# Last batch's cross attention: 64-row bf16 stacks in place of fp32 32-row tiles, with a new step order

### What does this kernel compute?

```python
x = x + attn(layernorm(x), Wq, bq, Wk, bk, Wv, bv, Wp, bp)      # causal
x = x + xattn(layernorm(x), ctx, ctx, mask, Wq, Wk, Wv, Wo)     # below
x = x + ffn(layernorm(x), gate_W, gate_b, expert_W, expert_b)

def xattn(query, key, value, mask, Wq, Wk, Wv, Wo):             # H = 16
    q, k, v = split(query @ Wq.T), split(key @ Wk.T), split(value @ Wv.T)
    scores = einsum('bhqd,bhkd->bhqk', q, k) / sqrt(8)
    attn = softmax(where(mask, -1e9, scores), axis=-1)
    return merge(einsum('bhqk,bhkd->bhqd', attn, v)) @ Wo.T

def ffn(x, gate_W, gate_b, expert_W, expert_b):                 # E = 8, K = 2
    p = softmax(maximum(x @ gate_W + gate_b, 1e-4))
    w = maximum(p, 0.1)
    comb = where(in_top_2(p), w / sum_of_the_two(w), 0)
    return einsum('bsef,bse->bsf', einsum('bsd,edf->bsef', x, expert_W) + expert_b, comb) / 2
```

### What does the change do?

The last batch's cross attention takes the same steps as the other three; the tiled steps, their constants, their two weight loads and their tiles in SBUF are gone. The planner's table of costs, its latencies, the limits on steps in flight (`AHEAD`) and the tie break (`ORDER`) have other values, so that all steps of all batches are ordered anew. The diff, cut to its core:

```diff
 TILE = 32
-SPARE = (16, 16, 0, 0)
-KEYS_OF = (1, 1, 0, 0)
 TILED_PEAKS = ((0, 0),)
-TILED_CROSS = B - 1
 
...
-    "split_peaks": (0, (("dve", 0.85, 0.1),)), "turn_peaks": (0.22, (("act", 0.5, 0.1), ("act", 1.5, 2.7))),
-    "split_xpeaks": (0, (("dve", 0.85, 0.1),)), "turn_xpeaks": (0.22, (("act", 0.5, 0.1), ("act", 1.5, 2.7))),
+    "split_peaks": (0, (("dve", 0.85, 0.1),)), "turn_peaks": (0.22, (("act", 0.5, 0.1), ("act", 1.25, 1.2))),
+    "split_xpeaks": (0, (("dve", 0.85, 0.1),)), "turn_xpeaks": (0.22, (("act", 0.5, 0.1), ("act", 1.25, 1.2))),
     "take_mix": (0, (ACT_COPY,)), "mix": (0.43, (("dve", 0.62, 0.1),)),
     "turn_mix": (0.43, (ACT_COPY,)), "add_attention": (0.87, (("dve", 0.75, 0.13),)),
     "xvalues": (0.86, (ACT_COPY,)), "xmix": (0.43, (("dve", 0.62, 0.1),)),
-    "project_xt": (0.86, (("act", 0.66, 0.13),) * 4), "tile_xpeak": (0.67, (("dve", 0.41, 0.1),)),
-    "turn_tile_xpeaks": (0.43, (DVE_COPY,)), "tile_xscores": (0.95, (ACT_COPY,)),
     "gate": (0.25, (("dve", 0.75, 0.1), ("act", 0.25, 0.1))), "choose": (0, (("dve", 4.6, 0.1),)),
     "turn_gate": (0.07, (("act", 0.22, 0.1),)), "expert_bias": (0.25, (DVE_COPY,)), "expert": (0.86, (DVE_COPY,)),
     "sum_experts": (0, (("pool", 2.9, 0.1),)),
     "context_keys": (0.52, (("dve", 1.6, 0.1), ("act", 0.35, 0.1), ("pool", 0.8, 0.1))),
     "split_context": (0, (("act", 0.35, 0.1), ("pool", 0.8, 0.1))),
-    "context_values": (0.22, (("act", 0.2, 0.1),)), "context_tile": (0.14, (("dve", 1.2, 0.1),)), "store": (0, ())}
-LATENCY, HOP, SWITCH, ISSUE, LAND = 0.22, 0.05, 0.0, 1.06, 2.7
-WINDOW, BUSY, COLD, FILLER, FILL = 3.413, 1.6, 0.5, 0.216, 0.7
-WARM = 1
+    "context_values": (0.22, (("act", 0.2, 0.1),)), "store": (0, ())}
+LATENCY, HOP, SWITCH, ISSUE, LAND = 0.22, 0.05, 0, 0.645, 1.9
+WINDOW, BUSY, COLD, FILLER, FILL = 3.413, 1.5, 0.5, 0.216, 1.0
 DRAIN, FORCE, CHILL = 0.09, 0, 0
-BIAS = (0.0, 0.0, 0.0, 0.0, 0.0, 0.2, 0.0, 0.0)
-AHEAD = {'peak': 3, 'tile_peak': 3, 'xpeak': 2, 'tile_xpeak': 1, 'scores': 2, 'xscores': 5, 'tile_xscores': 3, 'expert': 6}
-
-ORDER = ('scores', 'cross', 'scale', 'peaks', 'prepare', 'attend', 'context', 'experts')
+BIAS = (0.0, 0.0, 0.0, 0.0, 0.0, 0.0, 0.0, 0.0)
+AHEAD = {'peak': 4, 'tile_peak': 5, 'xpeak': 4, 'scores': 3, 'xscores': 4, 'expert': 2}
+
+ORDER = ('cross', 'context', 'scale', 'peaks', 'experts', 'prepare', 'scores', 'attend')
 
 
 def cost(step):
...
     if kind == "tile_peak":
-        return (1.2, 0.9, 1.1)[k[1]], (("dve", (0.56, 0.47, 0.61)[k[1]], 0.1),)
+        return (1.9, 1.3, 1.4)[k[1]], (("dve", (0.56, 0.47, 0.61)[k[1]], 0.1),)
...
-        if b == TILED_CROSS:
-            c["scale"] += [("project_xt", b, 0)]
-            for g in range(GROUPS):
-                c["scale"] += [("tile_xpeak", b, (g, j)) for j in range(4)] + [("turn_tile_xpeaks", b, g)]
-        else:
-            c["scale"] += [("project_xq", b, 0), ("split_xq", b, 0)] + [("xpeak", b, u) for u in range(len(XPEAKS))]
-            c["scale"] += [("split_xpeaks", b, 0), ("turn_xpeaks", b, 0)]
-        scores = "tile_xscores" if b == TILED_CROSS else "xscores"
-        c["cross"] += [(scores, b, h) for h in range(XPROBS)]
+        c["scale"] += [("project_xq", b, 0), ("split_xq", b, 0)] + [("xpeak", b, u) for u in range(len(XPEAKS))]
+        c["scale"] += [("split_xpeaks", b, 0), ("turn_xpeaks", b, 0)]
+        c["cross"] += [("xscores", b, h) for h in range(XPROBS)]
         for g in range(GROUPS):
-            c["cross"] += [("xvalues", b, g)] + [(scores, b, h) for h in (4 * g + 6, 4 * g + 7) if h < H]
-            c["cross"] += [("xmix", b, g)] + [(scores, b, h) for h in (4 * g + 8, 4 * g + 9) if h < H]
+            c["cross"] += [("xvalues", b, g)] + [("xscores", b, h) for h in (4 * g + 6, 4 * g + 7) if h < H]
+            c["cross"] += [("xmix", b, g)] + [("xscores", b, h) for h in (4 * g + 8, 4 * g + 9) if h < H]
         c["cross"] += [("turn_mix", b, 1), ("add_attention", b, 1)]
         c["experts"] += norm(b, 2) + [("gate", b, 0), ("choose", b, 0)] + [("expert", b, u) for u in range(3)]
         c["experts"] += [("turn_gate", b, 0), ("expert_bias", b, 0), ("sum_experts", b, 0)]
@@ -177,10 +160,6 @@
             c["experts"] += [("expert", b, u)] + [("sum_experts", b, u // 2)] * (u % 2)
...
-         "project_xt": lambda: [("turn_x", b, 1), values_of(4 * b + 3)],
          "xpeak": lambda: [("stacked", b, "x"), ("stacked", -1, "x")],
          "split_xpeaks": lambda: [("xpeak", b, len(XPEAKS) - 1)],
          "turn_xpeaks": lambda: [("split_xpeaks", b, 0)],
-         "tile_xpeak": lambda: [("context_tile", 0, 0), ("queries", b, k[0])],
-         "turn_tile_xpeaks": lambda: [("tile_xpeak", b, (k, 3))],
          "xscores": lambda: [("turn_xpeaks", b, 0)] + xvalues_before(b, k),
-         "tile_xscores": lambda: [("turn_tile_xpeaks", b, k // 4)] + xvalues_before(b, k),
-         "xvalues": lambda: [xscores(b, 4 * k + 3), ("context_values", b, 0)],
+         "xvalues": lambda: [("xscores", b, 4 * k + 3), ("context_values", b, 0)],
          "xmix": lambda: [("xvalues", b, k)] + [("turn_mix", b - 1, 1)] * (k == 0 and b > 0),
          "gate": lambda: [("turn_x", b, 2)],
          "choose": lambda: [("gate", b, 0)],
@@ -330,7 +305,7 @@
                 spare_banks = [i for i in range(BANKS) if bank_free[i] <= quiet]
                 if count > 0 and spare_banks:
...
-                    steps += [("warm", len(steps), (i, bank_uses[i], count))] * WARM
+                    steps.append(("warm", len(steps), (i, bank_uses[i], count)))
...
-                elif kind == "project_xt":
-                    wait_full(act, step)
-                    for i in range(GROUPS):
-                        ac.activation(xq_t[:, i], bank_of(step), ACT.Identity,
-                                      bias=lanes[:, SPARE[i] + 1:SPARE[i] + 2], scale=own[:, i:i + 1]
-                                      ).then_inc(xq_ready if i < 3 else taken_of(step), 1)
...
-                elif kind == "context_tile":
-                    last = slice(S2 * TILED_CROSS, S2 * TILED_CROSS + S2)
-                    link(ve.tensor_scalar(own_xkeys[:], spare, -1.0, 1.0, ALU.mult, ALU.add))
-                    link(ve.tensor_tensor(own_xkeys[:], own_xkeys[:], spare_mask, ALU.subtract))
-                    wait_full(dve, step)
-                    link(ve.tensor_tensor(xk_all[:], bank_of(step)[:, 0:S2], keep[:, last], ALU.mult))
-                    for v in range(2):
-                        r = 16 * v
-                        link(ve.tensor_scalar(xk_t[:, v], xk_all[:], own_xkeys[:, v:v + 1], lanes[:, r:r + 1],
-                                              ALU.mult, ALU.add))
-                        done = ve.scalar_tensor_tensor(out=xk_t[:, v], in0=neg_b[:, last], scalar=lanes[:, r + 1:r + 2],
-                                                       in1=xk_t[:, v], op0=ALU.mult, op1=ALU.add)
-                        if v:
-                            done.then_inc(taken_of(step), 1)
...
                     ve.tensor_copy(part[1], left).then_inc(done, 1)
-                elif kind == "tile_xpeak":
-                    grp, j = k
-                    if grp == 0 and j == 0:
-                        dve.wait_ge(xpeaks_cleared, 1)
-                    wait_full(dve, step)
-                    c = TILE * j + SPARE[grp]
-                    ve.tensor_reduce(tile_xpeaks[:, grp, :, c], bank_of(step)[:, 0:T * S2].rearrange("p (t k) -> p t k", t=T),
-                                     X_AXIS, ALU.max, negate=True).then_inc(taken_of(step), 1)
-                elif kind == "turn_tile_xpeaks":
-                    wait_full(dve, step)
-                    ve.tensor_tensor(xq_t[:, k], xq_t[:, k], bank_of(step), ALU.add).then_inc(taken_of(step), 1)
                 elif kind in ("mix", "xmix"):
...
-                elif kind == "tile_xpeak":
-                    grp, j = k
-                    if j == 0:
-                        if grp == 0:
-                            wait_taken(pe, ("context_tile", 0, 0))
-                        if grp < 3:
-                            pe.wait_ge(xq_ready, grp + 1)
-                        else:
-                            wait_taken(pe, ("project_xt", b, 0))
-                    bank_free(step)
-                    for t in range(T):
-                        last = te.matmul(bank_of(step)[:, S2 * t:S2 * t + S2], lane(xq_t, j)[:, grp, 128 * t:128 * t + 128],
-                                         lane(xk_t, j)[:, KEYS_OF[grp]], start=True, stop=True)
-                    last.then_inc(full_of(step), 1)
...
-                elif kind == "tile_xscores":
-                    grp, j = divmod(k, 4)
-                    if j == 0:
-                        wait_taken(pe, ("turn_tile_xpeaks", b, grp))
-                    bank_free(step)
-                    te.matmul(bank_of(step)[0:S2], lane(xk_t, j)[:, KEYS_OF[grp]], lane(xq_t, j)[:, grp],
-                              start=True, stop=True).then_inc(full_of(step), 1)
```

(45 more changed lines are left out.)

### What did one profiled run look like?

How to read it: one execution, slowest core, us unless ns; L and a number is a source line. 1 busy time by engine, 2 the same in 40 slices (tenths; PEclk the granted TensorE clock), 3 DMA queues, 4 the chain that set the end, 5 groups by cost and what they waited for, 6 DMA issues and landing times.

```text
span 367.0 us, 6956 instructions
## 1 busy us (share of the span) xinstructions
PE 330.3 (90%) x2574; PEld 171.6 (47%) x2583; DVE 250.1 (68%) x667; ACT 184.6 (50%) x348; POOL 133.5 (36%) x200
## 2 busy tenths in 40 slices
PE   8997969999899999998889989998898999996692
PEld 3574524344344553454533444452567566342340
DVE  6598896889779986699996817785223221645376
ACT  4721856768677579875657676527602302220000
POOL 4352642326543162333225764258100000038233
PEclk9998999999999999999999999999655555599587
DMA  4850530002330033030000040000000000000000
GB/s 105 219 136 16 138 97 4 0 4 74 103 88 2 4 98 81 4 86 5 0 5 2 2 115 2 2 4 3 29 1 0 2 0 2 0 1 0 29 2 29
DMA packets 19310, 13.68 MB, mean 37 GB/s; under 512 B 2636, under 2 KB 19276, under 8 KB 19276
## 3 DMA queue, kind: packets, MB, share of 16 engines
q1 hardware_dynamic: 19008, 13.00, 13.4%
q10 hardware_dynamic: 268, 0.23, 0.2%
HBM read 2.71 MB, written 1.05 MB: 10 GB/s over the span
## 4 chain that ended last, share of the span: by engine, by line
PE 55%; DVE 31%; ACT 6%; issue 4%; POOL 3%; ACTq 1%; DVEq 0%; POOLq 0%
DVE peaks L971 13%; PE banks L1128 7%; PE banks L1268 7%; PE banks L1371 6%; PE banks L1317 5%; PE banks L1342 5%; PE banks L1120 4%; PE banks L1333 3%; PE banks L1116 3%; DVE peaks L978 3%; PE banks L1236 3%; PE banks L1301 3%; DVE xpeaks L984 2%; DVE normed L947 2%; PE banks L1240 2%
## 5 line engine op out<-in xcount | busy, mean ns | idle before, releaser
L857 ACT ACTIVATE probs<-banks 128x512 f32<-128x512 f32 x160 | 88.2, 604 | 43.9 <-PE banks L1301 38.1
L971 DVE TENSOR_REDUCE peaks<-banks 128x1 f32<-128x384 f32 (+3 forms) x154 | 89.2, 633 | 16.5 <-PE banks L1240 16.4
L740 POOL TENSOR_SCALAR_AFFINE_SELECT probs<-probs 128x512 f32<-128x512 f32 (+1 forms) x80 | 44.1, 551 | 93.5 <-ACT probs L857 93.5
L751 POOL TENSOR_TENSOR yw<-yw 128x512 f32<-128x512 f32 (+2 forms) x42 | 35.0, 834 | 65.7 <-issue 39.9
L863 ACT ACTIVATE xprobs<-banks 77x512 f32<-77x512 f32 x64 | 34.1, 601 | 30.6 <-PE banks L1333 22.4
L1317 PE MATMUL banks<-probs,v_s 128*9 128x256 f32 (+3 forms) x512 | 43.3, 434 | 0.9 <-POOL probs L740 0.4
L1301 PE MATMUL banks<-q_stack,k_stack 64*128 64x384 bf16 (+3 forms) x256 | 39.3, 300 | 4.3 <-DVE xk_t L925 1.3
L1240 PE MATMUL banks<-k_stack,q_stack 62*128 62x256 bf16 (+3 forms) x224 | 41.5, 296 | 0.0
L1236 PE MATMUL banks<-causal_slot,pick_slot 64*128 64x128 bf16 (+2 forms) x308 | 38.2, 244 | 1.6 <-DVE peaks L971 0.9
L1371 PE MATMUL banks<-expert_w_s,normed_t 128*128 128x512 f32 x64 | 34.4, 650 | 1.4 <-DVE yw L1086 1.2
L1268 PEld LDWEIGHTS banks<-xk_t,probs 32*128 32x128 f32 x128 | 26.4, 306 | 9.2 <-issue 4.2
(11 more groups left out here) (176 smaller groups left out, 495.7 us busy)
## 6 DMA issues: line engine op xcount, KB each, us to landing
q_stack<-parts_q SPq DMA_DIRECT2D x24, 128.0 KB, 2.5
k_stack<-parts_k SPq DMA_DIRECT2D x24, 128.0 KB, 2.5
xq_stack<-parts_x SPq DMA_DIRECT2D x18, 128.0 KB, 2.5
state<-in_x SPq DMA_DIRECT2D x4, 256.0 KB, 4.8
out<-state SPq DMA_DIRECT2D x4, 256.0 KB, 2.3
expert_w_s<-in_expert_w SPq DMA_DIRECT2D x1, 512.0 KB, 5.0
xk_stack<-parts_x SPq DMA_DIRECT2D x6, 77.0 KB
q_stack<-peaks_t ACTq DMA_DIRECT2D x16, 8.0 KB
```

The lines of the kernel that those rows point to most:

```text
L740: gp.affine_select(out=v, in_=v, compare_op=ALU.is_ge, fill=0.0, base=0, pattern=pattern, channel_multiplier=-1).then_inc(causal_done, 1)
L751: link(gp.tensor_tensor(y[:, 0:n], y[:, 0:n], y[:, n:2 * n], ALU.add))
L857: ac.activation(probs[:, grp % 2, u, :], bank_of(step), ACT.Exp, scale=SCALE).then_inc(taken_of(step), 1)
L971: ve.tensor_reduce(peaks[:, f, t, heads[0]:heads[0] + n, s], bank_of(step)[:, 0:n * width].rearrange("p (h k) -> p h k", h=n), X_AXIS, ALU ...
```

### How long did it take before?

| | |
|---|---|
| time, median of 2 runs | 371.16 us (370.53 to 371.79) |
| profiled execution | 368.77 us, span 367.0 us |
| PE busy | 330.3 us, 90% of the span |
| DVE busy | 250.1 us, 68% |
| ACT busy | 184.6 us, 50% |
| POOL busy | 133.5 us, 36% |
| granted TensorE clock, mean | 0.886 |

### Faster or slower?

The kernel now needs 11.4% less time.

The kernel takes 329.61 us (median of 11 runs, 329.04 to 331.23) in place of 372.26 us (10 runs, 369.45 to 374.98). The ratio is 0.886 (0.8832 to 0.8889): 11% faster. The profiled execution took 331.23 us with a span of 329.5 us; the span before was 367.0 us.

The account below looks back on a forecast made before the run. The prediction took TensorE, at its lower clock of 1.2 GHz, to bound the kernel in the last batch's tiled stage. From 371 us it took the gain of 36 and added 4 back: 339 us, range 325 to 355 us.

Parts of the forecast that it names:

- the chain that came in: Last batch's stage: the steps the other batches have replace the tiled ones, 37 us in place of 73, a gain of 36.
- the tail: Behind the mix of the last batch: stays about as long as it is.
- Projection, split and copies: Start of the last batch's stage: projection, two copies, split and stack copies, then a landing of 2.5 us, together 9 us.
- The twelve reductions: Last batch's stage, after the copies: twelve reductions of 576 ns, 8 us with their fill.
- Split, turn and the landing of the maxima: Last batch's stage, after the reductions: split, turn, 1.27 us of issue and a landing like the stack's, 6 us.
- The exponentials with the last values and mixes: End of the last batch's stage: sixteen exponentials of 601 ns with the last values and mixes behind them, 14 us.
- 4 us back: Taken off the gain for the previous batch's experts in the gaps, a lower TensorE clock and waits before stacks.
- the way to a slower kernel: All four batches: TensorE stalls before stacks and maxima lose some 40 us, ending at 379 us; slower by over 2%: 0.04.

### Why was the prediction right, and where it missed?

It said 339 us, 325 to 355, and faster; the kernel took 329.61. The direction and the cause held. Of the steps behind the number, the end of the kernel was missed, and so were two terms of the chain that came in. "The stage" below is the stretch from the last batch's projection of the queries of cross attention to the turn of its mixed heads (255.0 to 328.3 us before), and "the tail" is what lies behind it.

**The main cause.** The last batch's tiled stage was bound by TensorE at the lower clock, and the bf16 stacks take that away: the stage fell from 73.4 to 40.9 us. With the order up to the stage kept step for step and only the tiles replaced, the kernel took 341.44 us for 370.43 (ratio 0.9209), 29 us less. With the new order up to the stage and the tiles it took 365.59 us for 370.43 (0.9842), 5 us less. The two together make 34 of the 43 us that the medians of the full change differ by. Of the other 9, some 2 are a drift of the kernel before (372.26 us at one time, 370.43 at the other); the rest comes only when both meet. The traces name one piece of it: the copies into the one stack wait until the batch before has used it, and the new order finishes that 5.4 us earlier relative to the projection.

**What the tiles cost.** Over the stage TensorE was busy 71.43 of 75 us at a mean granted clock of 0.59, and after the change 35.92 of 43 us at 0.97. That the clock is the larger part of this is an estimate. When two full-array matmuls of ones were put behind each tiled step (the kernel then took 406.42 us), eight records of the maxima's matmuls took 1.11 us where the clock was 1.00 and 1.99 us at 0.50. The 58.01 us that TensorE was busy at 0.50 between 260 and 320 us would by that ratio come to 32.4, and the stage's 71.43 to some 46; the stacks' 35.92, with more of the experts in them, are 10 us less again. A tiled stage that keeps 2.4 GHz throughout was not reached, so this split isn't shown. On the granted clock the Trainium skill, page "TensorE: Matmul & The Clock Gate", section "What's actually happening", says that "the default state is throttled, and activity releases the throttle". If activity is read as the busy time on the profile's row, this trace doesn't agree: 19.88 of 20 us of busy time, between 260 and 280 us, stood beside a clock of 0.50. A full row is no sign of a released clock.

**The chain that came in, term by term.** Projection, split and copies were put at 9 us and took 8.5 (257.99 to 266.48). The twelve reductions were put at 8 us and took 8.8 (to the end of the last at 275.23). Split, turn and the landing of the maxima were put at 6 us and took 4.8 (to 280.03). The exponentials with the last values and mixes were put at 14 us and took 18.9 (to 298.93). The chain is 40.9 us, not 37. The surplus lies in the last term, where the experts of the batch before share TensorE (eight pairs of their matmuls, some 9 us, run between 280 and 299 us). The prediction had taken 4 us back for these experts, for a lower clock and for waits in front of stacks in every batch, all in one sum. So the gain of 32 us that it kept agrees with the 32.4 measured in the stage in part by luck: the last term ran over by 4.9 us, the term before it came in 1.2 us short, and neither the lower clock nor the waits in every batch came.

**What failed: the tail.** The prediction took the experts of the batch before as hidden in the slow stage, and left the part behind the stage as it was. It fell from 38.7 to 30.6 us, the largest part of the 9 us by which the sum was too high. In the kernel before, ten of the sixteen expert matmuls of the batch before came behind the stage; VectorE's products and GpSimd's sums for them stood in front of the last layer norm, and from the state's sum to `rstd` (the scale of the norm) it took 9.6 us; after the change 2.3. With only the stacks put in, the tail took 30.9 us. But with the tiles kept and the whole plan made in the new order, it took 30.7 us too, behind a stage of 75.4 us. Over the kernels of this study the tail follows how many of those sixteen matmuls are left behind the stage: with ten it took 38.7 and 38.2 us, with eight 36.9, with none 30.6 to 30.9. So this gain comes from where the experts stand in the order, and either half of the change is enough to move them ahead.

**What did not come.** TensorE was to lose time in front of stacks because the new plan counts on a landing of 1.9 us where the trace shows 2.4. It waited for stacks 4.1 us in the whole span, 3.4 of it in the last batch's stage (1.20 at 266.48 and 2.23 at 280.03 us), where the way to a slower kernel had some 40 us of such waits. The part ahead of the stage is 258.0 us for 255.0. The old order itself took 258.7 us in another execution (the one with only the stage replaced), so the new plan's cost ahead of the stage is not distinguishable from nothing. The clock did not stay low in the gaps of the chain either: it was 0.97 over the stage.

One reading was loose: the exponentials of the kernel before did not wait for the matmuls of the maxima themselves but for those of the scores, which come behind them (22.4 of their 30.6 us of idle time).

### What carries over to other kernels?

A stretch with TensorE at 99% is not done when its work is counted: look at the granted clock, and at the work of other batches that the order leaves behind that stretch, which then stands in front of the end. When a planner orders the steps, replacing one path also reorders what lies ahead (with only the tiles switched off in the old planner, the part ahead of the stage took 277.3 us for 255.0); to price a change, freeze the order up to it. Price a changed path and a changed order one at a time and then together, since a shared buffer can tie them.

### What did the runs show of the hardware?

With two matmuls of ones over the full array as fillers behind each tiled step, the granted clock of the profiled execution stayed at 1.00 from 264 to 290 us, fell at 290 behind a stretch with TensorE busy 9.70 of 10 us, and stayed at 0.50 to 360 us with the same fillers among the tiles. Fillers that don't hold the clock cost at the lower rate: 1.03 us a pair in place of 0.60.

The same steps in the same order ran the first 40 us at a clock of 0.96 in the kernel before and at 0.79 in the one with only the stage replaced, and the projection of the last batch came at 255.0 and 258.7 us. The first 40 us of the latter:

```profile
0.00:40.00 40.00, 35.72 (x241) 23.41 (x242) 27.99 (x78) 14.49 (x20) 14.93 (x34) 0.79 0.41 108
```

A few microseconds ahead of the stage are therefore no evidence about an order.
